# Expert tiles ordered by pair, and the last stage's groups placed between late expert slots

**Profile.** The page is one execution under the profiler, slowest core; times in us unless marked ns, Lnnn a source line. Parts: engine busy times, 40 slices in busy tenths (PEclk is TensorE's granted clock), DMA queues, the critical chain, the costliest instruction groups (busy, mean ns, idle before and its releaser), DMA issues.

```text
span 1236.9 us, 33761 instructions
## 1 busy us (share of the span) xinstructions
PE 1035.4 (84%) x10984; PEld 853.6 (69%) x10985; DVE 913.2 (74%) x2604; ACT 832.5 (67%) x2543; POOL 418.8 (34%) x418
## 2 busy tenths in 40 slices
PE   3357999999999999999999999998796999999200
PEld 2335676777777767777677777775586999999200
DVE  3526587787786867868778778686878888888555
ACT  1545778878888788788887888876553555555145
POOL 0001022330431413414233043141256655555555
PEclk9568999999999999999999999998998999999655
DMA  3040000110101101101011010101336555554696
GB/s 106 1 154 27 2 28 27 44 55 11 53 34 35 53 13 48 59 11 53 26 41 54 11 53 34 44 28 64 96 99 206 156 159 164 156 163 149 225 386 247
DMA packets 59911, 104.33 MB, mean 84 GB/s; under 512 B 14224, under 2 KB 23184, under 8 KB 59856
## 3 DMA queue, kind: packets, MB, share of 16 engines
q1 hardware_dynamic: 39392, 59.37, 15.7%
q0 software_dynamic: 12960, 35.54, 7.9%
q10 hardware_dynamic: 7504, 8.73, 2.0%
HBM read 55.47 MB, written 48.14 MB: 84 GB/s over the span
## 4 chain that ended last, share of the span: by engine, by line
PE 67%; DVE 13%; ACT 6%; issue 6%; DMA 4%; POOL 3%; DVEq 0%; SPq 0%; ACTq 0%; POOLq 0%
PE bank L635 40%; PE bank L695 4%; ACT bank L1026 3%; PE bank L725 3%; PE bank L844 3%; DVE sb_nmax L1241 3%; PE bank L758 2%; PE bank L943 2%; PE bank L874 2%; PE bank L720 2%; POOL sb_pads L1651 2%; PE bank L864 1%; PE bank L889 1%; DMA sb_self_rows<-in_x 1%; PE bank L645 1%
## 5 line engine op out<-in xcount | busy, mean ns | idle before, releaser
L635 PE MATMUL bank<-sb_split_area 128*128 128x256 f32 (+1 forms) x1728 | 302.2, 328 | 14.3 <-DVE sb_split_area L1208 12.3
L635 PEld LDWEIGHTS bank<-sb_split_area 128*128 128x128 f32 x1728 | 253.8, 193 | 52.5 <-issue 19.4
L1026 ACT ACTIVATE bank<-bank,sb_nmax 128x256 f32<-128x256 f32 x512 | 231.4, 460 | 67.2 <-DVE sb_nmax L1241 67.2
L1629 POOL DMA_INDIRECT expert_rows<-sb_x,sb_place x128 | 126.4, 987 | 258.3 <-DVE sb_place L1436 222.1
L1637 POOL DMA_INDIRECT expert_results<-sb_w,sb_bdest x142 | 137.4, 967 | 92.2 <-DVE sb_w L1535 66.1
L1241 DVE TENSOR_REDUCE sb_nmax<-bank 128x2 f32<-128x512 f32 x256 | 158.8, 684 | 8.7 <-PE bank L695 7.9
L1611 POOL TENSOR_TENSOR sb_rstd<-sb_var_eps,sb_minus_half 128x2 f32<-128x2 f32 x64 | 47.9, 751 | 332.0 <-DVE sb_var_eps L1296 332.0
L1044 ACT ACTIVATE sb_w<-bank 128x512 f32<-128x512 f32 x256 | 133.4, 627 | 31.7 <-PE bank L725 31.7
L635 PE MATMUL bank<-sb_qk_area 128*128 128x256 f32 x852 | 120.2, 291 | 8.4 <-DVE sb_qk_area L1521 8.4
L635 PE MATMUL bank<-sb_split_area,sb_bhT 128*128 x852 | 115.9, 286 | 2.3 <-DVE sb_bhT L1526 2.2
L635 PEld LDWEIGHTS bank<-sb_qk_area 128*128 128x128 f32 x852 | 107.2, 192 | 9.0 <-DVE sb_qk_area L1521 8.9
(11 more groups left out here) (191 smaller groups left out, 2049.1 us busy)
## 6 DMA issues: line engine op xcount, KB each, us to landing
sb_self_rows<-expert_rows SPq DMA_DIRECT2D x71, 258.0 KB, 2.8
sb_w<-expert_results SPq DMA_DIRECT2D x32, 512.0 KB, 5.6
sb_self_rows<-in_x SPq DMA_DIRECT2D x16, 512.0 KB, 3.3
out<-sb_pads ACTq DMA_DIRECT2D x16, 512.0 KB, 5.1
sb_w<-in_L_ffn_w SPq DMA_DIRECT2D x2, 2048.0 KB, 12.3
sb_ctx_tm<-in_ctx SPq DMA_DIRECT2D x16, 240.0 KB, 3.7
expert_results<-sb_w,sb_bdest POOLq DMA_INDIRECT x142
expert_rows<-sb_pads SPq DMA_DIRECT2D x1, 2064.0 KB, 8.6
```

Of the source, the lines that this page charges most:

```text
L635: mm = pe.matmul(dst, lhs(a, c), rhs(b, c), start=(c == 0 and a == b), stop=(c == C - 1 and a == 1))
L1026: last = nc.scalar.activation(ps[:, t * S:(t + 1) * S], ps[:, t * S:(t + 1) * S], ACT.Exp, bias=nmax[:, b, t, h:h + 1], accum_out=esum[:, ...
L1629: pool.indirect_dma_start(lists, bass.IndirectOffsetOnAxis(ap=place[:, i, k:k + 1], axis=0), x2[:, k, i, :], None).then_inc(rows_sent, 16)
```

**Old kernel.**

| | us |
|---|---|
| median of 3 runs (range) | 1241.49 (1240.48 to 1242.83) |
| profiled execution, its own time | 1238.99 |
| its span in the trace | 1236.9 |

**Task.**

```python
x = _layernorm(x + self_attention(x))
x = _layernorm(x + cross_attention(x, ctx_1024, mask))
probs = softmax(x_flat @ router_w.T)                 # 8192 tokens, 8 experts
weights, indices = top_k(probs, 2)
hidden = relu(einsum('nc,ecf->nef', x_flat, w1))     # w1, w2: (8, 256, 256)
out_all = einsum('nef,efc->nec', hidden, w2)
out = sum(out_all[indices] * weights, axis=1)
x = _layernorm(x + out)
```

**Change tried.** Tiles are made by bucket (a pair and an expert): a tile of an expert stands in the bucket of the pair whose rows fill it, and the slots follow the buckets in order. The tables for that are 112 (early) or 128 (late) buckets wide, and come into their final place by a DMA. After slot `done_before(p)` all rows of pair p are done, so the group of stage C for pair p is placed at fixed slots: each engine does pieces of it between the pieces of late slots, which are no longer in a loop. Of a group's two additions one is on DVE and one on POOL, as before. The buffers of stage C move out of the experts' weights into areas of stage A.

```diff
+        cy_units = [a_rows ... x3, x2 ... x2, x2T, qxT, part of w2_sb]
-        def b_passes(engine, stages):
-            with engine.Fori(EARLY // RING, SLOTS // RING - 1) as i:
...
+        def b_passes(stages, work):
+            work = sorted(work, key=lambda w: w[0])
+            for n in range(EARLY, USED + 2):
+                for k, stage in enumerate(stages):
+                    if stage is not None and n - k < USED:
+                        stage((n - k) // RING, (n - k) % RING)
+                while work and work[0][0] <= n:
+                    work.pop(0)[1]()
+            for _, call in work:
+                call()
+        def done_before(p):
+            return min(USED, max(EARLY + E, TOPK * TOK // ROWS * (p + 1) + E - 1))
+        PLACE = [max(EARLY + E + 3 + 3 * p, done_before(p) + 3) for p in range(C_GROUPS)]
# SP: the tables, and the loads of a group between the loads of slots
+            def load_table(part):
+                sp.wait_ge(table_ready, part + 1)
+                sp.dma_start(tab[0:1, part, :, :]..., slot_int[0:SLOTS, part, :]).then_inc(table_loaded, 16)
+                sp.wait_ge(table_loaded, 16 * part + 16)
+            for n in range(EARLY, USED + 1):
+                while issued < C_GROUPS and (PLACE[issued] + 2 <= n or n == USED):
+                    for k in range(SENDS):
+                        sp.wait_ge(by_sent[k], 16 * T * len(range(k, done_before(issued), SENDS)))
+                    for j in range(CB):
+                        load_sums(issued, j)
+                    issued += 1
+                if n < USED:
+                    sp.wait_ge(bempty[4 + n % 2], (n - RING) // 2 + 2)
+                    load_rows(n, n % RING)
# ACT
+                work += [(PLACE[p] + 4.2, c_norm(p, 0)), (PLACE[p] + 5.2, c_norm(p, 1)), (PLACE[p] + 6.2, c_store(p))]
# DVE (bucket tables, their 7 doubling steps, then the slots' columns)
+                while shift < n:
+                    then(nc.vector.tensor_tensor(ends[:, 1 - k, at:at + n], ends[:, k, at:at + n],
+                                                 ends[:, k, at - shift:at + n - shift], ALU.add))
+                    k, shift = 1 - k, 2 * shift
...
+                work += [(PLACE[p] - 1, c_sum(p)), (PLACE[p], c_stats(p, 0)), (PLACE[p] + 1, c_stats(p, 1)),
+                         (PLACE[p] + 2, c_mean(p)), (PLACE[p] + 3.5, c_shift(p))]
+            b_passes([b_rows_T, b_up, b_down], work)
# POOL
+                work += [(PLACE[p], c_sum(p, 1)), (PLACE[p] + 3, c_root(p))]
+            b_passes([None, None, b_send], work)
```

More of the change, by code:

```diff
@@ L63 @@
 BIG = 3.0e38
[L66 to L67 removed]
+K_IDENT, K_UPPER, K_IOTA, K_LIST, K_CODE, K_PART, K_DEST, K_PAD, K_UNUSED, K_PICK, K_PICKX, K_END = np.cumsum(
+    [0, P, P, E, E, PAIRS * E + 1, 1, TT * TOPK, E * T, E * T, G, C])
 FIRST_PASSES = 4
@@ L165 @@
     ("w2load", 0, None), ("load", 0, None), ("load", 1, None), ("load", 2, None), ("load", 3, None),
-    ("load", 4, None), ("load", 5, None), ("maskload", 0, 15), ("load", 6, None), ("load", 7, None),
+    ("load", 4, None), ("maskload", 0, 15), ("load", 5, None), ("load", 6, None), ("load", 7, None),
     ("load", 8, None), ("load", 9, None), ("load", 10, None), ("padrows", 0, None), ("padrows", 1, None),
-    ("load", 11, None), ("load", 12, None), ("load", 13, None), ("load", 14, None), ("load", 15, None),
-    ("load", 16, None), ("load", 17, None),
+    ("tabload", 1, None), ("load", 11, None), ("load", 12, None), ("load", 13, None), ("load", 14, None),
+    ("load", 15, None), ("load", 16, None), ("load", 17, None),
 ]
@@ L248, in build @@
         list_at = const[:, K_LIST:K_LIST + E]
-        slot_no = const[0:1, K_SLOT:K_SLOT + SLOTS]
+        NBK = PAIRS * E
+        bucket_e = const[:, K_CODE:K_CODE + NBK + 1]
+        slot_here = const[:, K_PART:K_PART + 1]
         upper = sb("upper", [P, P], BF16)
@@ L340, in build @@
         place = sb("place", [P, TT, TOPK], I32)
[L342 to L349, removed]
-        LATE = SLOTS - EARLY
[L351 to L354, removed]
+        consumed = sb("consumed", [P, E])
+        LATE = SLOTS - EARLY
+        filled = sb("filled", [P, PAIRS, E])
+        tiles = sb("tiles", [P, E + NBK])
+        sizes = const[:, K_UPPER:K_UPPER + NBK]
+        ends = sb("ends", [P, 2, NBK // 2 + NBK + 1])
+        starts = sb("starts", [P, NBK + 1])
+        here = sb("here", [P, NBK + 2])
+        tiles_i = here[:, 0:NBK].bitcast(I32)
+        slot_col = sb("slot_col", [P, 2, 2])
+        slot_int = sb("slot_int", [P, 2, 2], I32)
+        tab = sb("tab", [1, 2, SLOTS, 2], I32)
         tab_pad = sb("tab_pad", [1, E], I32)
@@ L360, in build, with cy @@
         bdest = sb("bdest", [P, RING, T], I32)
-        cy_of = [w[:, :, :, :].rearrange("p e x f -> p (e x f)")
-                 .rearrange("p (q j k f) -> p q j k f", q=CQ // 2, j=CB, k=TOPK) for w in (w1_sb, w2_sb)]
+        cy_units = [a_rows[:, k, :, :].rearrange("p t c -> p (t c)") for k in range(3)] + \
+            [x2[:, k, :, :].rearrange("p t c -> p (t c)")[:, 0:TT * D] for k in range(TOPK)] + \
+            [x2T[:, :, :].rearrange("p c t -> p (c t)"), qxT[:, :, :].rearrange("p c t -> p (c t)"),
+             w2_sb[:, :, :, :].rearrange("p e f c -> p (e f c)")[:, SENDS * T * D:SENDS * T * D + TT * D]]
+        def cy(q, j, k):
+            return cy_units[q * CB + j].rearrange("p (k f) -> p k f", k=TOPK)[:, k, :]
         csum = pads[:, :, :, :].rearrange("p e t c -> p (e t c)")[:, 0:CQ * CB * T * D]\
             .rearrange("p (q i c) -> p q i c", q=CQ, i=CB * T)
-        cstats = sb("cstats", [P, CQ, CB * T, 6])
-        cmv = sb("cmv", [P, CQ, CB * T, 2])
+        at = CQ * CB * T * 6
+        cstats = router_T[:, 0:at].rearrange("p (q i x) -> p q i x", q=CQ, i=CB * T)
+        cmv = router_T[:, at:at + CQ * CB * T * 2].rearrange("p (q i x) -> p q i x", q=CQ, i=CB * T)
         cve = sb("cve", [P, CQ, CB * T])
@@ L419, in build @@
         table_ready = sem("table_ready")
+        table_loaded = sem("table_loaded")
+        filled_ready = sem("filled_ready")
         tab_pad_ready = sem("tab_pad_ready")
@@ L580, in load_rows @@
             def load_rows(m, s):
-                row = sp.value_load(tab_row[0:1, bass.ds(m, 1)], min_val=0, max_val=E * CAP + (E - 1) * ROWS)
+                part = 0 if isinstance(m, int) and m < EARLY else 1
+                row = sp.value_load(tab[0:1, part, bass.ds(m - EARLY * part, 1), 0], min_val=0, max_val=E * CAP + (E - 1) * ROWS)
                 sp.dma_start(bx[:, s, :, :].rearrange("p t c -> p (t c)"),
                              lists[bass.ds(row, ROWS), :].rearrange("(p t) c -> p (t c)", t=T)).then_inc(bx_loaded[s], 16)
+            def load_table(part):
+                sp.wait_ge(table_ready, part + 1)
+                sp.dma_start(tab[0:1, part, :, :].rearrange("o n x -> o (n x)"), slot_int[0:SLOTS, part, :])\
+                  .then_inc(table_loaded, 16)
+                sp.wait_ge(table_loaded, 16 * part + 16)
             def early_rows(n):
@@ L594, in _ @@
             passes(sp, SP_ORDER, SP_TAIL, {"xload": load_x, "ctxload": load_ctx, "maskload": load_mask},
-                   {"w2load": load_w2, "padrows": write_pads, "load": early_rows}, PAIRS - 1)
+                   {"w2load": load_w2, "padrows": write_pads, "tabload": load_table, "load": early_rows}, PAIRS - 1)
             sp.wait_ge(rows_sent, 16 * TILES * TOPK)
@@ L598, in _, with load_sums @@
             sp.wait_ge(pads_written, 16 * E)
[L599 to L613, removed]
-                  .then_inc(cy_loaded[q * CB + j], 16)
[L616 to L620, removed]
-                    for j in range(CB):
-                        sp.wait_ge(csum_ready[j], n + 1)
-                        load_sums(n + CQ, j)
+            def load_sums(p, j):
+                q = p % CQ
+                if p >= CQ:
+                    sp.wait_ge(csum_ready[j], p - CQ + 1)
+                sp.dma_start(cy_units[q * CB + j].rearrange("p (k f) -> p k f", k=TOPK), result_batches[p * CB + j])\
+                  .then_inc(cy_loaded[q * CB + j], 16)
+            issued = 0
+            for n in range(EARLY, USED + 1):
+                while issued < C_GROUPS and (PLACE[issued] + 2 <= n or n == USED):
+                    for k in range(SENDS):
+                        sp.wait_ge(by_sent[k], 16 * T * len(range(k, done_before(issued), SENDS)))
+                    for j in range(CB):
+                        load_sums(issued, j)
[3 more added lines that the diff above has]
+                    load_rows(n, n % RING)
             for q in range(CQ):
@@ L960, in b_down @@
             def b_down(g, s):
+                part = 0 if isinstance(g, int) and g * RING + s < EARLY else 1
                 if isinstance(g, int):
-                    pe.wait_ge(table_ready, 1 if g * RING + s < EARLY else 3)
-                e = pe.value_load(tab_e[0:1, bass.ds(g * RING + s, 1)], min_val=0, max_val=E - 1)
+                    pe.wait_ge(table_loaded, 16 * part + 16)
```

(187 more changed lines are left out.)

48 lines of the change are left out of this document (9 added, 39 removed), and 8 rows, old and new, of tables (ACT_TAIL, PE_TAIL).

**Effect.** The edit saved 0.92% of the run time.

| | before | after |
|---|---|---|
| median us (range) of 4 runs each | 1240.99 (1239.12 to 1242.83) | 1229.45 (1227.38 to 1229.89) |
| profiled execution, its own time | 1238.99 | 1229.41 |
| its span | 1236.9 | 1227.6 |

The ratio is 0.9908, 95% interval 0.989 to 0.9925: faster by 0.9%. The windows of the changed kernel, in the columns of the earlier trace rows, show where stage C went: the last stretch with hardly any PE was 87 us long and is 27 us now, and the stretch from 1060 us is no longer one of a full PE.

The account below looks back on a forecast made before the run. Late slots were taken as bound by TensorE, with VectorE becoming the bound after the change; 1241.5 - 58 + 31 + 5 + 3 = 1222.5 us, predicted as 1222 us, 1207 to 1238 in 8 of 10 cases.

Parts of the forecast that it names:

- What goes off the end: After the last slot: stage C's 84 us alone shrink to an estimated 26 us for the last group, so 58 us go.
- The pace between the slots: Slots 28 to 70: VectorE becomes the bound, 173 us where TensorE needed 142, so stage B grows by 31 us.
- have room: Late slots: ScalarE and GpSimd, busy 38.63 and 39.75 of 70 us, were taken to have room for stage C's pieces.
- the prediction's rival: Stage C's loads and stores land late, VectorE stops some 2 us per group: another 30 us, about 1252 us; slower 0.10.
- A lower TensorE clock: Same rival, between slots: TensorE, waiting, is granted a lower clock; within the 30 us, no size of its own; slower 0.10.
- Waits for loads: Near the end: VectorE's waits for loads cost perhaps 5 us.
- The tables: The wider tables with their DMA cost 3 us, in a stretch where VectorE matters.

**Why the prediction came out as it did.**

**The main cause.** The change makes the kernel faster by 0.9% (1240.99 to 1229.45 us, ratio 0.989 to 0.9925) because fourteen of the sixteen groups of the last stage now run between expert slots, whose TensorE time covers part of VectorE's work: from the last slot's first VectorE operation to the end it is 31.0 us instead of 91.0. It gains only a sixth of that, since 51 us come back: 37.6 in the slots with groups between them, 6.0 at the first group's load, 7.1 ahead of slot 28, where the groups begin. Most of the 37.6 is one meeting in each group, where VectorE waits for GpSimd and is then held up by its addition: about 1.8 us each time, by estimate 25 us over 13.7 groups. The profiles and medians were 9.3 and 11.5 us apart.

**What goes off the end: right.** The prediction took 26 us for the last group's sends, load, statistics, root, normalization and store, and so 58 us saved. Measured: 60.0 us. From the last send's issue on, the landing took 2.70 us and the last load 4.54 us.

**The pace between the slots: right in its limit, wrong in its sum.** The prediction said that VectorE becomes the bound and that stage B grows by 31 us, from 3.03 us of VectorE per slot and 3.05 per group, 12.1 us for three slots and a group. The stretch from slot 29 to the last slot, 70, grew by 37.6 us, at 12.5 us for most cycles of three slots and a group. The two numbers are near each other by luck. VectorE's own work was over-sized: without waits its operations follow each other faster, 2.66 us to a slot (3.32 us from slot 44 to 45, with 0.66 us of statistics in it), and a cycle needs 10.5 us: three slots, twice 0.66 us of statistics, 1.07 us of the other pieces and 0.15 us of the shift. What filled it up was the step that failed, that ScalarE and GpSimd "have room" because they are busy 39 and 40 of 70 us: GpSimd's busy share said nothing of when its pieces are done. It comes one slot behind VectorE with two sends, then does the root (1.04 us) and the next group's addition (1.27 us), while VectorE, in order, needs both. So VectorE waited 0.7 us for the root and then spent 1.25 us on a shift that takes 0.15 us without the addition beside it: 1.8 of the 2.0 us by which the cycle exceeds VectorE's work.

Five runs bear on this. With the root a slot earlier the kernel took 1216.4 us; with the root and POOL's addition both a slot earlier, and no work less, 1206.4 us, at 10.94 us a cycle, the 10.5 us of VectorE's work and half a microsecond of one operation held up beside the addition. With VectorE's shift a slot later, and with it only ScalarE's normalization and the store, it took 1235.0 us: the statistics of the second batch, next in VectorE's order, then waited 2.0 us in each group for the addition. With those statistics cut to 8 of 256 columns it took 1220.7 us, so VectorE did set the pace behind the meeting. With half of every store left out it took 1228.3 us, against the prediction's rival, that loads and stores land late and stop VectorE for 2 us in every group; the run at 10.94 us a cycle even had the DMA engines busier (0.85 of the time, against 0.73). A lower TensorE clock, the other half of that rival, was at most a small part: nine of thirteen cycles took 12.5 us at a granted clock of 1.00 (2.4 GHz all through), and the four at 0.87 took 0.5 us more, 2 us in all.

**Waits for loads: 5 us predicted near the end, 6.0 us found at the first group.** VectorE stood 5.46 us before the first addition. All 26 slots that the first pair may depend on (0 to 25) must be sent before its load, and its addition stands at slot 28; the load, issued at 1019.12 us, follows the sends, and the addition starts at 1023.25. The placement leaves 3 slots from the last needed one to that addition, and 5 to 14 for the next thirteen groups; no later addition between the slots waited in that profile.

**The tables: 3 us predicted, 7.1 measured.** All of it is there at slot 0 (891.16 us instead of 884.08). The first table took VectorE 8.4 us (848.91 to 857.28) instead of 5.2 (848.12 to 853.29), on the path: VectorE's next operations of stage A, and behind them the load of the experts' second matrix, w2 (10.04 us instead of 9.02), moved back by it, so that this load ended 5.9 us later. With the bucket order kept and all groups behind the last slot the delay at slot 28 was 6.1 us; over the profiles of the changed kernel and its six variants it was 5.2 to 11.5 us, so its last microseconds are not settled; the change also moves the first slots' transpositions within stage A's order, which no run shows alone. The kernel with all groups behind the last slot took 1236.5 us, 3.4 less than before (ratio 0.9957 to 0.9983): the pair order pays for its tables by itself, since the first groups' loads no longer wait for the last slot; VectorE's first addition behind it came 8.9 us sooner, and from the last slot's first VectorE operation to the end it was 82.1 us instead of 91.0. The prediction had not seen that.

Sum of the four steps in the profiles: -60.0 + 37.6 + 6.0 + 7.1 = -9.3 us, against -58 + 31 + 5 + 3 = -19 forecast. The direction and the range held; the likeliest time, 1222 us, missed the median by 7 us. In the profiles the miss is 9.7 us: 6.6 in the pace, 4.1 in the tables, 1.0 in the loads, less 2.0 at the end.

**What to carry to other kernels.**

Work moved between the steps of another engine's loop is priced by order as well as by busy time: write down, for each piece that one in-order engine hands to another, at which step it is done there, and leave a whole step between. A helper engine that was 57% busy before its new pieces, and 68% with them, can still be a step late every time. And when a wait is taken away, look at what stands next in the order before counting it as saved: moving the waiting operation moved the wait, moving its producer removed it.

**What the runs showed of the hardware.**

VectorE and GpSimd held each other up where both read SBUF. A VectorE shift of four numbers lasted 1.25 us when it started beside a GpSimd addition of 1.27 us, and ended with it; a VectorE subtraction of 512 columns from SBUF lasted 1.20 us instead of 0.68 when it began 0.65 us before the end of such an addition. The other way round, a GpSimd addition that began 0.04 us after a VectorE addition of 0.69 us, at 1189.73 us in the kernel before, lasted 1.77 us, where the shortest took 1.25. VectorE's statistics of 256 columns, with one SBUF input, and its operations of 512 columns with one input in PSUM kept their lengths (0.41 and 0.68 us) in all runs, beside such additions too. One input was no safeguard by itself: a VectorE cast of two columns, from SBUF to SBUF, that began with a GpSimd addition, at 1029.61 us in the changed kernel, lasted 1.32 us instead of 0.17. The Trainium skill, page "SBUF — State Buffer", section "SBUF: two separate sides", calls the port pair that the two engines share an exclusive lock, not a bandwidth split, taken for a whole instruction, and for VectorE it names operations in a two-port mode or with two SBUF inputs; the traces agree with 1.25 us and 1.20 us. A busy GpSimd instruction can so cost an engine that is the bound, even where nothing waits for its result.
